# Stacked high and low parts for the scores of layers 4 and 6, and their odd units by ACT, DVE and GpSimd

## The chip, the core and the metric

The kernel runs on one core of a Trainium2 chip. The metric is the device time of one execution in microseconds (us), launch by launch; lower is better. The engines have the names of the profile: PE is TensorE's matmul, PEld its weight load, DVE is VectorE, ACT ScalarE, POOL GpSimd, SP SyncE. Each engine and each DMA queue works its own list of instructions in order and waits on semaphores for the others. PE's clock has two levels, 1.2 and 2.4 GHz; the profile gives the granted clock as a share of the higher one.

## What is computed

A stack of four gated cross-attention layers with a feed-forward block behind each, over `x` of shape (4, 512, 128), with a context of 77 rows a sequence. The program counts attention and feed-forward blocks together, so that the blocks are 0 to 7. Blocks 4 and 6 (here: layers 4 and 6) are attention with 16 heads of 8 channels. From the reference, cut:

```python
def _L2_xattn_ref(x, y, Wq, Wkv, Wo):              # layer 4
    q = (x @ Wq.T).reshape(B, LQ, 16, 8).transpose(0, 2, 1, 3)
    kv = (y @ Wkv.T).reshape(B, LK, 16, 16).transpose(0, 2, 1, 3)
    k, v = jnp.split(kv, 2, axis=-1)
    q, k = _rope(q), _rope(k)
    probs = jax.nn.softmax(jnp.einsum('bhqd,bhkd->bhqk', q, k), axis=-1)
    out = jnp.einsum('bhqk,bhkd->bhqd', probs, v)
    return out.transpose(0, 2, 1, 3).reshape(B, LQ, 128) @ Wo.T
```

Layer 6 is the same with biases, a scale of 8 ** -0.5, a mask and no rotation. Layer 3 is a mixture of eight experts of which each row takes two, layer 5 three cycles of a small coupling network, layer 7 a mixture with all experts computed.

## The kernel before

The four sequences are worked in two pairs; `s` (0 or 1) is the sequence within a pair, and the program is the same for both pairs. `schedule()` writes one list of steps, and every engine goes through that list in order and issues what is its own in each step. So the order of the list is the order of every engine's queue. Matrix products go through the helper `mm` (L773), transposes through `tr` (L814), all ACT work through `f` (L1173); in the trace these lines stand for all of their callers, which are told apart by their tiles. PSUM has six slots: two big ones S0, S1 for scores, T0, T1 for transposes, G0, G1 for the rest.

`small_attention(l, between, fills)` (L166) works layers 0, 4 and 6. A unit is 8 heads times 128 queries of a sequence: (s, hf, t), 16 units, the first eight of sequence 0. In step k the list holds, in this order: what `between[k]` says; scores and `less_max` of unit k; exp of unit k-1; in odd steps the transpose of a head tile (`turn_heads`), in even ones the output projection (`project_tile`); the value product `mix_values` of unit k-3; the transposes `turn_probs` of unit k-2. In layer 4 step 8 does its `between` work at the end and the scores of unit 8 after it, as these are sequence 1.

A unit of layers 4 and 6 passes through the engines like this. `scores` (L859): PE multiplies the queries of 128 rows (all 128 channels, float32) with the block-diagonal keys `kbd` of four heads, 308 columns, twice; in layer 6 two float32r matmuls of an identity with `barred` add the mask. `less_max` (L1597): DVE takes the maximum of each head from PSUM (L1604) and subtracts it into SBUF (L1608). `exp` (L1246): ACT. `turn_probs` (L882, L1261): PE transposes five blocks, ACT copies them to `pT` in two copies. `mix_values` (L893, L1617): PE multiplies with the values, a column of ones beside them gives the sums; DVE takes the reciprocal (L1619) and multiplies (L1620) into `xn`. `turn_heads` and `project_tile` bring that to `x` (L1636) with statistics for the next norm (L1640).

Only layer 0 treats its odd units in another way, set by `by_pool(l, k)` (L672): ACT copies the scores to SBUF (L1241), DVE takes the maximum from there, GpSimd subtracts (L1473), and ACT's exp waits for GpSimd.

Ahead of the units: `project_context(l, s)` (L1091, L1426, L1841) makes keys and values of a sequence. PE projects, DVE rotates or adds the bias (L1846 to L1850), GpSimd spreads the 77 key columns to 16 x 77 with a mask of heads (L1430), DVE copies the values (L1853). `project_queries(l, s)` (L1105, L1860) does the queries: PE, then in layer 4 three DVE instructions (L1864, L1868, L1870). In layer 4 both contexts are made in the expert stage ahead (steps 16 and 17 of `between`, L363), the queries of sequence 0 in step 33 of it, those of sequence 1 in step 8 of the attention; in layer 6 context and queries of sequence 0 at the end of layer 5's loop (n = 20), of sequence 1 in step 6.

The expert rows of layer 3 come back by way of DRAM. `row_out` (L1816) copies a tile of rows out of PSUM by DVE, `send_rows` (L1293) stores groups of them from ACT's queue, `rows_back(s)` (L1456) gathers them with eight indirect DMAs on GpSimd's queue, and `combine(s)` (L1823) adds them to `x` by DVE. For sequence 1 `rows_back` stands in step 0 and `combine` in step 6 of layer 4's attention:

```python
small_attention(4, {0: (lambda: do("rows_back", 1),),
                    6: (lambda: do("combine", 1), lambda: norm_stats(4, 1)),
                    7: (lambda: norm_apply(4, 1),),
                    8: (lambda: norm_turn(4, 1), lambda: do("project_queries", 4, 1, turn(), turn())),
```

Layer 7 already splits float32 operands into a float32r high part, copied by ACT, and a low part, the difference by DVE (`split_tokens`, `split_weights`, tile `parts`, L1765, L1770).

## Time and profile before

| what | us |
|---|---|
| runs of the kernel before | 1414.2, 1418.81, 1424.22 |
| their median | 1418.81 |
| span of the profiled execution | 1422.1 |
| PE busy in that span | 1311.4 (92%) |
| DVE, ACT, POOL busy | 759.2, 704.6, 205.3 |
| chain that ended last, share by engine | PE 75%, DVE 11%, ACT 5%, POOL 3% |
| mean granted PE clock | 0.968 |

The profiled execution has no time of its own beside its span; the span lies 3.3 above the median of the runs and within them. Busy time of an engine is an average over all stages. The chain goes back from the last instruction, at each step to what released it. Matmul ends are modelled, so the pace of PE is read from the starts. Layer 4 of the first pair begins at 441 us and layer 6 at 552; the second pair does the same 696 us later.

### The profile page before, as it was taken

To read this page: it belongs to the slowest core of one execution; us is meant where nothing else is said; L and a number is where in the kernel's file an instruction comes from. 1 tells how busy PE (TensorE), PEld (TensorE's weight loads), DVE (VectorE), ACT (ScalarE), POOL (GpSimd) and SP (SyncE) were. 2 spreads that over 40 slices of the span, in tenths; PEclk is the share of its full clock that TensorE was granted. 3 is DMA by queue.
4 is the path that set the end of the run, shared out by engine and by line. 5 is a ranking of instruction groups with operands and counts; after the bars stand their busy time and mean duration, and the time that the engine had idled before them with its cause. 6 is when DMAs were issued, how large, how long until landed. Compare 5 with 4: busy or idle time off the path is not lost.

```text
span 1422.1 us, 23276 instructions
## 1 busy us (share of the span) xinstructions
PE 1311.4 (92%) x8544; PEld 1082.2 (76%) x8544; DVE 759.2 (53%) x2099; ACT 704.6 (50%) x1486; POOL 205.3 (14%) x195
## 2 busy tenths in 40 slices
PE   6898899999988988999988989999999989899998
PEld 4696577778986766879966866777788967587898
DVE  6575544565417647744257825545643366576532
ACT  4563455555534354445457535555554335545453
POOL 1054100002142001000012610000203220010000
PEclk9899999999999899999999999999999979999999
DMA  7000000004483100000000000000228530000000
GB/s 275 1 1 1 1 1 1 1 1 162 119 291 108 57 1 0 6 1 16 1 16 1 1 1 1 1 1 1 73 90 270 165 139 0 1 1 2 0 9 8
DMA packets 30381, 64.87 MB, mean 46 GB/s; under 512 B 3358, under 2 KB 19008, under 8 KB 29504
## 3 DMA queue, kind: packets, MB, share of 16 engines
q1 hardware_dynamic: 15728, 49.56, 10.0%
q10 hardware_dynamic: 12496, 9.62, 2.1%
q0 software_dynamic: 2048, 4.20, 0.9%
q8 instruction: 72, 1.18, 0.3%
q14 instruction: 37, 0.30, 0.1%
HBM read 54.33 MB, written 9.04 MB: 45 GB/s over the span
## 4 chain that ended last, share of the span: by engine, by line
PE 75%; DVE 11%; ACT 5%; POOL 3%; issue 3%; DMA 3%; SPq 0%; DVEq 0%; POOLq 0%; ACTq 0%
PE psum L773 65%; PE psum L814 10%; DVE xn L1540 1%; ACT arenaB L1173 1%; POOL rows_dram L1453 1%; POOL arenaA L1461 1%; DMA arenaA<-rows_dram 1%; POOL rs L1415 1%; ACT arenaA L1173 1%; DMA rows_dram<-xn,row_at 1%; DVE arenaA L1891 1%; DVE nmax L1604 1%; DVE arenaC L1592 1%; DVE x L1826 1%; ACT probs L1173 1%
## 5 line engine op out<-in xcount | busy, mean ns | idle before, releaser
L1173 ACT ACTIVATE arenaB<-psum 128x512 f32<-128x512 f32 x448 | 167.9, 426 | 102.7 <-PE psum L814 101.3
L1173 ACT ACTIVATE arenaA<-psum,vec 128x512 f32<-128x512 f32 (+1 forms) x208 | 125.6, 614 | 157.9 <-PE psum L773 157.2
L773 PE MATMUL psum<-arenaD,arenaB 128*128 128x128 f32 (+2 forms) x1440 | 188.6, 280 | 7.3 <-ACT arenaB L1173 7.3
L773 PE MATMUL psum<-moe,arenaA 128*128 128x128 f32 x1504 | 187.5, 280 | 3.3 <-DVE gt L1713 1.6
L773 PEld LDWEIGHTS psum<-moe,arenaA 128*128 128x128 f32 x1504 | 181.1, 196 | 8.4 <-issue 3.8
L1173 ACT ACTIVATE probs<-probs,nmax 128x589 f32<-128x589 f32 x128 | 100.8, 788 | 173.6 <-DVEq L1687 173.5
L773 PEld LDWEIGHTS psum<-arenaD,arenaB 128*128 128x128 f32 (+1 forms) x1440 | 175.3, 195 | 12.8 <-ACT arenaB L1173 11.7
L1684 DVE CUSTOM_DVE_ANT_0 probs<-psum,shift 128x589 f32<-128x589 f32 x128 | 98.7, 771 | 150.5 <-PE psum L773 148.9
L814 PE MATMUL psum<-w_first,probs 128*128 128x128 f32 (+2 forms) x1120 | 161.8, 276 | 4.4 <-POOL probs L1479 2.5
L773 PE MATMUL psum<-seen,qh 128*128 128x512 f32 (+1 forms) x512 | 154.4, 423 | 0.0
L1415 POOL TENSOR_TENSOR rs<-ve,half_power 128x4 f32<-128x4 f32 x36 | 37.4, 1039 | 809.4 <-DVE ve L1522 805.6
L814 PEld LDWEIGHTS psum<-w_first,probs 128*128 128x128 f32 (+2 forms) x1120 | 132.5, 145 | 24.7 <-issue 19.0
L773 PEld LDWEIGHTS psum<-seen,qh 128*128 128x128 f32 x512 | 87.8, 191 | 64.2 <-issue 64.2
L1173 ACT ACTIVATE probs<-probs 128x616 f32<-128x616 f32 x96 | 68.8, 717 | 61.8 <-DVE probs L1608 53.1
L1173 ACT ACTIVATE arenaA<-psum 128x512 f32<-128x512 f32 (+2 forms) x130 | 57.2, 448 | 81.6 <-PE psum L773 40.8
L1661 DVE SCALAR_TENSOR_TENSOR x<-psum,gt,x 128x128 f32<-128x128 f32 x128 | 36.0, 344 | 110.7 <-PE psum L773 110.7
L773 PEld LDWEIGHTS psum<-arenaA,arenaB 128*128 128x128 f32 (+1 forms) x640 | 78.1, 192 | 9.7 <-issue 9.2
L773 PE MATMUL psum<-arenaA,arenaB 128*128 128x128 f32 (+1 forms) x640 | 83.7, 278 | 0.0
L773 PE MATMUL psum<-parts 128*128 128x512 f32 x336 | 83.4, 398 | 0.0
L1604 DVE TENSOR_REDUCE nmax<-psum 128x8 f32<-128x616 f32 x80 | 63.7, 796 | 35.1 <-PE psum L773 35.1
L1695 DVE TENSOR_SCALAR probs<-probs,rsum 128x589 f32<-128x589 f32 x128 | 68.1, 532 | 4.5
L773 PEld LDWEIGHTS psum<-parts 128*128 128x128 f32 x336 | 61.2, 188 | 11.7
(230 smaller groups left out, 1998.5 us busy)
## 6 DMA issues: line engine op xcount, KB each, us to landing
moe<-in_w_moe_dram SPq DMA_DIRECT2D x60, 512.0 KB, 5.4
moe<-in_w_moe_dram SPq DMA_DIRECT2D x2, 4096.0 KB, 12.8
moe<-in_w_folds_dram SPq DMA_DIRECT2D x3, 1024.0 KB, 11.2
outs_dram<-arenaC ACTq DMA_DIRECT2D x8, 384.0 KB, 5.5
rows_dram<-arenaB SPq DMA_DIRECT2D x2, 960.0 KB, 13.7
arenaA<-rows_dram SPq DMA_DIRECT2D x2, 768.0 KB, 5.4
arenaA<-rows_dram ACTq DMA_DIRECT2D x2, 768.0 KB, 9.9
w_l<-in_w_l_dram ACTq DMA_DIRECT2D x1, 1500.0 KB, 14.1
```

The costliest lines, as they stand in the source:

```text
L773: return nc.tensor.matmul(out, lhsT, rhs, start=start, stop=stop, skip_group_check=shared)
L814: return nc.tensor.transpose(out, in_, ident[0:p, 0:p])
L1173: return nc.scalar.activation(out, in_, func, **kw)
L1415: nc.gpsimd.tensor_tensor(rs[:, s, int(again), :], ve[:, s, int(again), :], half_power[:, 0:NT], ALU.pow)\
L1453: nc.gpsimd.indirect_dma_start(dram[f"rows{s}"], bass.IndirectOffsetOnAxis(ap=row_at[:, s, n:n + 1], axis=0), xn[:, s, n % NT, :], None).t ...
L1461: nc.gpsimd.indirect_dma_start(back[s][:, 128 * n:128 * n + 128], None, dram[f"outs{s}"], bass.IndirectOffsetOnAxis(ap=row_at[:, s, n:n + ...
L1540: last = v.tensor_scalar(xn[:, s, t, :], x[:, s, t, :], mv[:, s, t, 0:1], rs[:, s, r, t:t + 1], ALU.subtract, ALU.mult)
L1592: v.tensor_tensor(qn[0:p, n % 2, :].rearrange("p (h d) -> p h d", h=16), slot(i, 1024, p).rearrange("p (h d) -> p h d", h=16), hn[0:p, 2 + ...
L1604: v.tensor_reduce(nmax[:, k % 4, :], sc, AX, ALU.max, negate=True).then_inc(*unit_max.mark(l, s, hf, t))
L1661: last = v.scalar_tensor_tensor(x[:, s, t, :], slot(i, 128, at=128 * t), gt[:, s, 7, E * t + e:E * t + e + 1], x[:, s, t, :], ALU.mult, AL ...
L1684: v.tensor_tensor_reduce(row_probs[k % 4], slot(i, 589), shift1[:, s, t, h:h + 1].broadcast_to([128, 589]), 1.0, 3.0e38, ALU.add, ALU.min, ...
L1695: v.tensor_scalar(row_probs[k % 4], row_probs[k % 4], rsum[:, k % 4, 1, 0:1], None, ALU.mult)\
```

## The change

Four things change, all for layers 4 and 6. The queries are split into a high part (float32r, rounded by an ACT copy) and a low part (the difference, by DVE), and the keys likewise by DVE. A head group of 64 channels has its high query part on one half of the 128 partitions and the low part on the other, so that one matmul contracts over both; the keys of a half of the heads stand on both halves of the partitions, as high and as low, so that the scores of four heads are two float32r matmuls (`part` 0 and 1) of 308 columns that add up in PSUM. For that the key weights are laid out twice (256 columns), GpSimd's spreading goes over 4 x 8 x 77 elements, and a step `stack_queries` comes behind `project_queries`. Second, `by_pool` holds for the odd units of every layer. Third, `project_context(6, 0)` moves from n = 20 to n = 18. Fourth, tiles move: values of sequence 0 and the key scratch go into `probs`, the mask too, the stacked keys into the place of `arenaD`, the stacked queries into that of `qh` and `kh`, the unstacked queries into `arenaC` and `arenaA`. `keys_split` guards the scratch: sequence 1's keys of a layer are not split before GpSimd has spread those of sequence 0.

```diff
-        ("twist", 128), ("cos", 512), ("sin", 512), ("block", 16), ...
+        ("twist", 128), ("cos", 512), ("sin", 512), ("block", 8), ...
...
-               31: (...), 33: (lambda: do("project_queries", 4, 0, turn(), turn()),)}
+               31: (...), 33: (lambda: do("project_queries", 4, 0, turn(), turn()), lambda: do("stack_queries", 4, 0))}
...
-                        8: (..., lambda: do("project_queries", 4, 1, turn(), turn())),
+                        8: (..., lambda: do("project_queries", 4, 1, turn(), turn()), lambda: do("stack_queries", 4, 1)),
...
+        if n == 18:
+            do("project_context", 6, 0, gen(), big())
         if n == 20:
-            do("project_context", 6, 0, gen(), big())
             do("project_queries", 6, 0, turn(), turn())
+            do("stack_queries", 6, 0)
...
-                        6: (..., lambda: do("project_queries", 6, 1, gen(), turn())),
+                        6: (..., lambda: do("project_queries", 6, 1, gen(), turn()), lambda: do("stack_queries", 6, 1)),
...
         def by_pool(l, k):
-            return l == 0 and k % 2 == 1
+            return k % 2 == 1
@@ scores (PE) @@
-                    pe.wait_ge(*(rotated.at(l, s) if l == 4 else reader_did("q", l, s)))
+                    pe.wait_ge(*low_part.at("q", l, s))
...
                     for r in range(2):
-                        h = 4 * (2 * hf + r)
-                        last = mm(slot(i, 4 * KEYS, at=512 * r), rot[s][:, 0, t * 128:(t + 1) * 128],
-                                  kbd[s][:, h:h + 4, :].rearrange("p j k -> p (j k)"), stop=l == 4, shared=l == 6)
+                        for part in range(2):
+                            a = (4 * part + 2 * hf + r) * 4 * KEYS
+                            last = mm(slot(i, 4 * KEYS, at=512 * r), query_parts[:, s, hf, t * 128:(t + 1) * 128],
+                                      key_stack[s][:, a:a + 4 * KEYS], start=part == 0, stop=part == 1 and l == 4, shared=l == 6)
@@ project_context (PE) @@
-                last = mm(slot(i, KEYS), W[wk], cT)
-                if l == 4:
-                    last = mm(slot(i, KEYS, at=KEYS), W[wkr], cT)
+                for turned, w in enumerate((wk, wkr) if l == 4 else (wk,)):
+                    for half in range(2):
+                        last = mm(slot(i, KEYS, at=KEYS * (2 * turned + half)), W[w][:, 128 * half:128 * half + 128], cT)
@@ stack_queries (ACT) @@
+            def stack_queries(l, s):
+                act.wait_ge(*rotated.at(l, s))
+                for half in range(2):
+                    rows_of = slice(64 * half, 64 * half + 64)
+                    last = f(query_parts[rows_of, s, half, :], query_temp[l, s][rows_of, 0, :], ACT.Copy)
+                last.then_inc(*high_part.mark("q", l, s))
@@ project_context (GpSimd) @@
-                pool.wait_ge(*reader_did("kv", l, s))
-                nc.gpsimd.tensor_tensor(kbd[s], rot[s][:, 1, 0:KEYS].unsqueeze(1).broadcast_to([128, 16, KEYS]),
-                                        W["block"].unsqueeze(2).broadcast_to([128, 16, KEYS]), ALU.mult)\
+                pool.wait_ge(*keys_split.at(l, s))
+                nc.gpsimd.tensor_tensor(key_stack[s].rearrange("p (n h k) -> p n h k", n=4, h=8),
+                                        key_temp[1].unsqueeze(2).broadcast_to([128, 4, 8, KEYS]),
+                                        W["block"].unsqueeze(1).unsqueeze(3).broadcast_to([128, 4, 8, KEYS]), ALU.mult)\
                     .then_inc(*heads_ready.mark(l, s))
@@ project_context (DVE), behind the rotation or the bias over two halves @@
+                dve.wait_ge(*free[i].at("kv", l, s))
+                if (l, s) != (4, 0):
+                    dve.wait_ge(*heads_ready.at(*((l, 0) if s else (4, 1))))
+                link(v.tensor_copy(high.bitcast(F32R), kk))
+                v.tensor_tensor(low.bitcast(F32R), kk, high, ALU.subtract).then_inc(*keys_split.mark(l, s))
@@ stack_queries (DVE) @@
+            def stack_queries(l, s):
+                dve.wait_ge(*high_part.at("q", l, s))
+                for half in range(2):
+                    of, to = slice(64 * half, 64 * half + 64), slice(64 - 64 * half, 128 - 64 * half)
+                    last = v.tensor_tensor(query_parts[to, s, half, :], query_temp[l, s][of, 0, :],
+                                           query_parts[of, s, half, :].bitcast(F32), ALU.subtract)
+                last.then_inc(*low_part.mark("q", l, s))
```

## Rows read from the trace of the kernel before

**Rows 1.** Timeline, layer 4, sequence 1: start, us, engine, line, tiles, count.

```profile
489.12 1.20 PE L773 MATMUL psum<-arenaD,kh 128*128 128x308 f32 x4
...
490.16 0.30 PE L814 MATMUL psum<-w_first,xn 128*128 128x128 f32 x1
...
492.03 1.20 PE L773 MATMUL psum<-arenaD,kh 128*128 128x308 f32 x4
```

**Rows 2.** Timeline, layer 6, step 6 and the start of step 7.

```profile
567.77 0.34 PE L773 MATMUL psum<-ctx_pad,w_l 128*128 128x77 f32 x2
...
573.12 1.20 PE L773 MATMUL psum<-arenaD,qh 128*128 128x308 f32 x4
...
573.85 0.23 DVE L1620 TENSOR_TENSOR xn<-psum,rsum 128x64 f32<-128x64 f32 x1
...
574.45 0.28 PE L814 MATMUL psum<-w_first,xn 128*128 128x128 f32 x1
```

**Rows 3.** Groups by line and form: count, busy us, mean ns, idle before, releaser.

```profile
L1608 DVE TENSOR_TENSOR probs<-psum,nmax 128x616 f32<-128x616 f32 x80 | 64.0, 800 | 2.7
L1604 DVE TENSOR_REDUCE nmax<-probs 128x8 f32<-128x616 f32 x16 | 12.2, 760 | 5.0 <-ACT probs L1173 4.8
L1173 ACT ACTIVATE probs<-psum 128x616 f32<-128x616 f32 x16 | 10.9, 682 | 7.2 <-PE psum L773 7.2
L1173 ACT ACTIVATE probs<-probs 128x616 f32<-128x616 f32 x96 | 68.8, 717 | 61.8 <-DVE probs L1608 53.1 <-POOL probs L1473 8.4
L1473 POOL TENSOR_TENSOR probs<-probs,nmax 128x616 f32<-128x616 f32 x16 | 19.5, 1216 | 10.2 <-DVE nmax L1604 10.2
L1430 POOL TENSOR_TENSOR arenaD<-kh,w_l 128x1232 f32<-128x1232 f32 x4 | 9.1, 2264 | 11.1 <-DVE kh L1850 10.6 <-DVE kh L1848 0.5
L1173 ACT ACTIVATE parts<-seen 128x512 fp32r<-128x512 f32 x4 | 2.5, 620 | 0.0
L1765 DVE TENSOR_TENSOR parts<-seen,parts 128x512 fp32r<-128x512 f32 x4 | 2.8, 692 | 4.3 <-ACT parts L1173 4.3
L1848 DVE TENSOR_TENSOR kh<-kh 128x77 f32<-128x77 f32 x2 | 0.6, 301 | 0.1
L1848 DVE TENSOR_TENSOR qh<-qh 128x77 f32<-128x77 f32 x2 | 0.5, 243 | 0.1
```

**Rows 4.** Timeline, start of layer 4, sequence 0, up to the combine.

```profile
440.73 0.28 DVE L1821 COPY arenaC<-psum 128x128 f32<-128x128 f32 x1
440.87 2.34 PE L773 MATMUL psum<-arenaD,qh 128*128 128x308 f32 x8 [0.62 <-DVE qh L1870]
...
443.96 1.02 POOL L1461 DMA_INDIRECT arenaA<-outs_dram,row_at  x1 [12.13 <-DMA outs_dram<-arenaC]
...
446.04 0.75 ACT L1173 ACTIVATE arenaB<-psum 128x512 f32<-128x512 f32 x2
...
446.84 1.33 PE L773 MATMUL psum<-arenaD,arenaB 128*128 128x72 f32 x10
...
452.84 0.95 POOL L1461 DMA_INDIRECT arenaA<-outs_dram,row_at  x1 [0.30 <-issue]
...
455.46 2.31 DVE L1826 SCALAR_TENSOR_TENSOR x<-arenaA,plc,x 128x128 f32<-128x128 f32 x8 [1.01 <-DMA arenaA<-outs_dram,row_at]
```

**Rows 5.** Timeline, layer 4: three places where PE starts after a wait.

```profile
461.96 0.48 PE L814 MATMUL psum<-w_first,xn 128*128 128x128 f32 x1 [3.90 <-DVE xn L1620]
...
476.56 2.34 PE L773 MATMUL psum<-arenaD,kh 128*128 128x308 f32 x8 [1.51 <-DVE kh L1870]
...
496.94 0.33 PE L814 MATMUL psum<-w_first,xn 128*128 128x128 f32 x1 [0.83 <-DVE xn L1620]
```

**Rows 6.** Windows of 1.5 us: busy by engine, PE clock, DMA share, GB/s.

```profile
404.50:406.00 1.50, 0.64 (x2) 0.29 (x2) 0.00 (x0) 0.12 (x1) 0.00 (x0) 0.50 1.16 330
...
410.50:412.00 1.50, 1.50 (x15) 1.50 (x15) 0.29 (x1) 0.63 (x2) 1.20 (x2) 0.97 0.00 0
...
473.00:474.50 1.50, 1.50 (x3) 0.34 (x1) 0.69 (x1) 0.00 (x0) 0.00 (x0) 0.50 0.00 0
```

More of the change, by code:

```diff
@@ L41 @@
 W_MOE = [("fc", 4096), ("pj", 4096)]
-W_L2 = [("wq2", 128), ("wqr2", 128), ("wk2", 128), ("wkr2", 128), ("wv2", 128), ("wo2", 128),
+W_L2 = [("wq2", 128), ("wqr2", 128), ("wk2", 256), ("wkr2", 256), ("wv2", 128), ("wo2", 128),
         ("cw1", 128), ("cw2", 128), ("cw3", 128), ("cw4", 128), ("gw1", 64), ("gw2", 32), ("gw3", 128),
-        ("twist", 128), ("cos", 512), ("sin", 512), ("block", 16), ("before", 64), ("earlier", 128), ("ones", 128), ("gate1", 8)]
-W_L3 = [("wq3", 128), ("wk3", 128), ("wv3", 128), ("wo3", 128), ("gate3", 8)]
+        ("twist", 128), ("cos", 512), ("sin", 512), ("block", 8), ("before", 64), ("earlier", 128), ("ones", 128), ("gate1", 8)]
+W_L3 = [("wq3", 128), ("wk3", 256), ("wv3", 128), ("wo3", 128), ("gate3", 8)]
 W_GROUPS = [("first", W_FIRST), ("second", W_SECOND), ("rest0", W_REST0), ("l2", W_L2), ("l3", W_L3)]
@@ L49 @@
         ("bq1", 8), ("bk1", 8), ("bv1", 8), ("vb3", 1), ("br3", 8), ("cb1", 1), ("cb2", 1), ("cb3", 1), ("cb4", 1), ("gb1", 1),
-        ("gb2", 1), ("gb3", 1), ("ar", 1), ("qb3", 1), ("kb3", 1), ("b1_3", 32), ("g", 8), ("steps", 4), ("places", 16)]
+        ("gb2", 1), ("gb3", 1), ("ar", 1), ("qb3", 1), ("kb3", 2), ("b1_3", 32), ("g", 8), ("steps", 4), ("places", 16)]
 ROWS = [("b2_3", 128)]
@@ L447, in signal @@
             return signals[name]
+        F32R = mybir.dt.float32r
         W = {}
@@ L473, in program @@
         eps = sb("eps", [128, 1])
-        mask = sb("mask", [128, NT * KEYS], I32)
         barred = sb("barred", [128, NT, 4 * KEYS], mybir.dt.float32r)
@@ L500, in program @@
         arenaB = sb("arenaB", [128, 5 * L])
-        arenaD = sb("arenaD", [128, 5120])
+        with nc.sbuf_tensor("arenaD", [128, 5120], F32) as arenaD:
+            pass
+        key_parts = sb("key_parts", [128, 5120], mybir.dt.float32r)
+        values_b = sb("values_b", [128, 720])
         probs = sb("probs", [128, 4464])
+        mask = probs[:, 3696:3696 + NT * KEYS].bitcast(I32)
         nmax = sb("nmax", [128, 4, 8])
         rsum = sb("rsum", [128, 4, 2, 8])
-        qh = sb("qh", [128, 2, L])
-        kh = sb("kh", [128, 2, L])
+        with nc.sbuf_tensor("qkh", [128, 4 * L], F32) as qkh:
+            pass
+        query_parts = sb("query_parts", [128, 2, 2, L], mybir.dt.float32r)
+        qh, kh = [qkh[:, 2 * L * n:2 * L * n + 2 * L].rearrange("p (i q) -> p i q", i=2) for n in range(2)]
         cross1 = sb("cross1", [128, H1, 128])
@@ L519, in program @@
             pass
-        parts_all = sb("parts", [128, 8 * L], mybir.dt.float32r)
+        parts_all = sb("parts", [128, 8 * L], F32R)
         psum = ctx.enter_context(nc.psum_tensor("psum", [128, 8 * 512], F32))
@@ L548, in program @@
         hid_after = arenaC[:, 0:4 * L].rearrange("p (f q) -> p f q", f=FT)
-        F32R = mybir.dt.float32r
         def parts_at(a):
@@ L633, in program @@
         heads_ready = signal("heads_ready")
+        keys_split = signal("keys_split")
         mean_ready = signal("mean_ready")
@@ L1842, in project_context @@
                 dve.wait_ge(*filled[i].at("kv", l, s))
-                rt = rot[s]
-                kk = rt[:, 1, 0:KEYS]
+                kk, turned = [key_temp[0][:, 2 * n:2 * n + 2, :] for n in range(2)]
+                high, low = [key_temp[1][:, 2 * n:2 * n + 2, :] for n in range(2)]
+                if (it[0], l, s) != (0, 4, 0):
+                    dve.wait_ge(*keys_split.value(4 * it[0] + NS * (l // 6) + s))
                 if l == 4:
-                    v.tensor_tensor(kk, slot(i, KEYS), W["cos"][:, 0:KEYS], ALU.mult)
-                    link(v.tensor_tensor(rt[:, 1, 128:128 + KEYS], slot(i, KEYS, at=KEYS), W["sin"][:, 0:KEYS], ALU.mult))
-                    v.tensor_tensor(kk, kk, rt[:, 1, 128:128 + KEYS], ALU.add).then_inc(*free[i].mark("kv", l, s))
-                else:
-                    v.tensor_scalar(kk, slot(i, KEYS), V("kb3"), None, ALU.add).then_inc(*free[i].mark("kv", l, s))
+                    cos, sin = [W[n][:, 0:KEYS].unsqueeze(1).broadcast_to([128, 2, KEYS]) for n in ("cos", "sin")]
+                    v.tensor_tensor(kk, slot(i, 2 * KEYS).rearrange("p (n k) -> p n k", n=2), cos, ALU.mult)
+                    link(v.tensor_tensor(turned, slot(i, 2 * KEYS, at=2 * KEYS).rearrange("p (n k) -> p n k", n=2), sin, ALU.mult))
+                    v.tensor_tensor(kk, kk, turned, ALU.add).then_inc(*free[i].mark("kv", l, s))
+                else:
+                    for half in range(2):
+                        last = v.tensor_scalar(kk[:, half, :], slot(i, KEYS, at=KEYS * half), V("kb3", half), None, ALU.add)
+                    last.then_inc(*free[i].mark("kv", l, s))
+                dve.wait_ge(*free[i].at("kv", l, s))
[3 more added lines that the diff above has]
+                v.tensor_tensor(low.bitcast(F32R), kk, high, ALU.subtract).then_inc(*keys_split.mark(l, s))
                 dve.wait_ge(*filled[n].at("val", l, s))
@@ L1873, in project_queries @@
                         .then_inc(*free[j].mark("q", l, s))
+                    dve.wait_ge(*free[j].at("q", l, s))
+                    dve.sem_inc(*rotated.mark(l, s))
+            def stack_queries(l, s):
+                dve.wait_ge(*high_part.at("q", l, s))
+                for half in range(2):
+                    of, to = slice(64 * half, 64 * half + 64), slice(64 - 64 * half, 128 - 64 * half)
+                    last = v.tensor_tensor(query_parts[to, s, half, :], query_temp[l, s][of, 0, :],
+                                           query_parts[of, s, half, :].bitcast(F32), ALU.subtract)
+                last.then_inc(*low_part.mark("q", l, s))
             def global_net(s, part, i):
```

38 lines of the change are left out of this document (20 added, 18 removed).

## The prediction

> **What bounds the kernel now.** I read the page first: its chain that ended last is three quarters PE, so matmul time counts where PE sets the pace, and other engines count where PE waits for them. The change touches the attention of layers 4 and 6 alone, so the timeline of those stages came next, then the groups by form for the price of each operation, then the clock in short windows.
>
> Layer 4, second sequence [rows 1]: the score matmuls of a unit start at 489.12 us, the next PE work at 490.16, the next unit's scores at 492.03. A unit lasts 2.9 us, PE runs without a gap, and the scores take 1.04 of it: two matmuls of 308 columns, two passes each, 0.26 a pass. PE is the bound there. In layer 6 the scores start at 573.12 and other PE work at 574.45 [rows 2], 1.33, of which 0.29 are the two float32r matmuls that add the mask, 0.145 each.
>
> The first sequence of layer 4 is different. Its scores start at 440.87 [rows 4]. GpSimd begins the eight row gathers of the MoE layer at 443.96 and the last at 452.84; each takes 0.95, so its queue is free at 453.79. DVE starts to add the rows to x (combine) at 455.46. PE then stands still for 3.9 until 461.96 [rows 5], because DVE, busy with that sum, is late with a softmax division. So what PE does from 446.84 to about 458 lies beside the gathers, and the gathers cost nothing there today.
>
> **The change part by part.**
>
> *Scores.* A unit becomes four float32r matmuls of 308 columns. At the mask's price [rows 2] that is 4 x 0.145 = 0.58 instead of 1.04, 0.46 less. Bounds: 0.13 each (half a present pass) saves 0.52; 0.26 each, if weight loads are not hidden behind matmuls this short, saves nothing. I take 0.145, the nearest row, since the mask's matmuls load a weight each too. It counts only in steps in which PE sets the pace: some seven in the second half of each layer, 3.2 a layer. The way of an odd unit is now ACT copy 0.68, DVE maximum from SBUF 0.76, GpSimd 1.22, ACT exp 0.72 [rows 3], 3.4 without a wait. Its transposes come two units later, some 6 us after its scores, so this fits. ACT carries 0.34 more a unit (0.75 of probability copies, 0.72, 0.34 and half a head copy), DVE 0.4 less (half of a subtraction of 0.80), both under the new pace of 2.45. DVE's relief ends PE's wait for a division near the end of layer 4, 0.8 [rows 5], and I take the same for layer 6.
>
> *Query split.* Before the first scores of each sequence stand two new ACT copies and two new DVE subtractions: 2 x 0.62 + 2 x 0.69 and hand-overs, 2.75 us (the layer-7 splits in rows 3 have as many columns). There are four places in a pair of sequences:
> (4,0): the scores move from 440.87 to 443.6. DVE does the last row copy, at 440.73 today [rows 4], after its subtractions, so the store of the expert rows and with it the gathers start 2.75 later.
> (4,1): PE waits today for DVE's last rotation before the scores at 476.56, idle 1.51 [rows 5]; the split is on the path in full, +2.75.
> (6,0): 0 to 2.75. The context matmuls that stood just before the queries move two steps ahead and give some back; I take the middle, 1.4.
> (6,1), step 6 of layer 6: DVE gets a second key addition, a key copy and a key subtraction (0.3 each at most, by the key sums in rows 3), a wait of 1.24 for ACT, and subtractions of 1.38: 3.5, of which some 0.8 falls into its present gaps. Behind them in its queue stand the maximum and subtraction of unit 6, a projection, and the softmax division that PE waits for. That division ends 6.3 after the step's start today (567.77 to 574.08 [rows 2]), then 9.0; PE, which comes to it after 6.7 today and 0.2 earlier then, loses 2.5.
>
> *Keys.* The GpSimd product is twice as wide, 2 x 2.26 = 4.5 us [rows 3]. For layer 4 it runs while PE waits for rows by DMA until about 405 [rows 6] (in the first window PE is busy 0.64 of 1.5), so I cost it, and DVE's wait for it, at nothing; without that cover it would be 2.3 a pair. In layer 6 it ends about when the split queries do. The further key matmuls are below 0.3 a place and lie in the sums above.
>
> One row bears on DVE beside GpSimd: the key sum of sequence 1 (into kh), with both inputs in SBUF, took 0.30, that of sequence 0 (into qh) 0.24 [rows 3]; the first began while GpSimd still read SBUF. The Trainium skill (SBUF — State Buffer, Who interferes with whom) says that a DVE instruction with two SBUF inputs and a GpSimd instruction that reads SBUF shut each other out for a whole instruction. By that rule the split subtractions of (6,1) would wait for the end of the 4.5 us product, an estimate of 1.4 more a pair; by the row it is 0.06. I use the row.
>
> *The wait that decides.* GpSimd works its queue in order, and in the program the gathers of step 0 stand ahead of the subtraction of unit 1, which is now GpSimd's. So unit 1 waits until all eight are issued. Behind it ACT's queue holds exp of unit 1, then the probability copies of unit 0, then the rest; PE's queue stops at the value matmul of unit 0. Step by step [rows 4]: the gathers start at 443.96 + 2.75 = 446.7 and free GpSimd 9.83 later, 456.5. Then 1.2 for the subtraction, 0.7 for exp, 0.75 for two copies, 0.2 of hand-overs: PE's value matmul of unit 0 starts at 459.4 instead of 446.84. PE, whose four score units are done by 448, has then idled some 11 us.
>
> Now the clock. In the window from 404.5, in which PE starts again after a wait for DMA, it stood at 0.50 (1.2 GHz), and only from 410.5 at 0.97 [rows 6]. So I let the first 5.5 us after 459.4 run at half. From the value matmul of unit 0 to that of unit 2 PE has two units' work, 4.9 at full clock; 5.5 us at half do 2.75 of it, the rest takes 2.1: it starts at 467.0, and DVE is done with it at 468.9. Only then, by its order, DVE turns to the combine, today at 455.46: 13.4 late. From there to PE's next start 6.5 pass as today (455.46 to 461.96), to 475.4, PE again idle some 3.5; and, as today, the stretch until the queries of sequence 1 are done runs at half clock (0.50 still in the window from 473 [rows 6]): 14.6 to the scores of unit 8, plus 2.75. That is 492.7 instead of 476.56, 16.2 late. PE was idle just before, so I add 1.3 for scores at half clock.
>
> *Sum for a pair of sequences.* Layer 4: 16.2 + 1.3 - 3.2 - 0.8 = +13.5. Layer 6: 1.4 + 2.5 - 3.2 - 0.8 = -0.1. Nothing later swallows it, since PE leads on. Two pairs: +26.8 on the profiled span of 1422.1, 1448.9. The median of the runs is 3.3 below that span, so 1445.
>
> **Rivals.**
>
> *R1, the clock stays.* The same wait, but PE's idle time before 475.4 is short enough to leave 2.4 GHz, the 14.6 become some 9.6, the 1.3 falls away: 6.3 less a pair, 1445 - 12.6 = 1432. For: by my sum that idle is 3.5, today 3.9. Against: after the 3.9 the clock was low for more than 11 us [rows 5, 6].
>
> *R2, not slower: the wait lies beside the gathers anyway.* Today's path of this stretch runs through the gathers and the combine, not through PE. If the late units can be made good beside them, the combine starts at 455.46 + 2.75, and a pair pays 2.75 + 2.75 - 3.2 - 0.8 - 0.1 = +1.4: 1421, and down to 1408 if the 0.46 counts in 14 more steps a pair. It decides at the combine: if that starts before 460, R2 holds. Against: in DVE's order the divisions of units 0 to 2 stand ahead of the combine, and they need PE.
>
> *R3, the matmuls give nothing.* If float32r matmuls of 308 columns take 0.26 each, 0.46 x 14 a pair is gone, +13: 1458. For: such short ones never follow each other four in a row today. Against: the mask's two.
>
> **How the numbers follow.** Forecast 0.47, R1 0.25, R2 0.18, R3 0.10. The predicted time is the forecast's, 1445. The range goes down into R2 and up to R3, 1412 to 1458. About 1%, 14 us, is what a measurement of this kernel can tell from no change: faster is below 1404.6, slower above 1433. Slower is nearly all of the forecast, half of R1 and R3, 0.70. Faster is the lower tail of R2, 0.05. The rest, 0.25, is the same.
>
> **What would show it.** Right: GpSimd's first subtraction of layer 4 comes straight after the eighth gather; ACT's exp waits for GpSimd some 10 us in each pair and PE stands still as long; from the layer's first scores to the combine it is 10 to 13 us more; scores of a unit take 0.55 to 0.6 and units of the second half 2.45. Wrong: a subtraction of unit 1 ahead of the gathers or between them, a PE gap below 5 us there, or units of the second half as long as now because ACT's copies come late.

## The result, and the profile after

The changed kernel takes 1470.05 us (median of 4 runs, 1469.98 to 1472.64) beside 1421.51 for the kernel before (median of four runs, of which the table of the time before has three): a ratio of 1.0347, 95% interval 1.0304 to 1.0389. The forecast was slower, 1445, with 1458 as the upper end: the sign was right, the size about half of the 48.5 us.

The profile's first lines (span; busy time, share and instructions of each engine; granted PE clock in 40 slices):

```profile
span 1468.2 us, 23421 instructions
...
PE 1306.2 (89%) x8568; PEld 1089.7 (74%) x8568; DVE 764.6 (52%) x2103; ACT 734.9 (50%) x1534; POOL 260.8 (18%) x227
...
PEclk9899999999996798999999999999999869989999
```

The span grew by 46.1 while PE's busy time fell by 5 (1311.4 before): the time is in waits and in the clock. To find where, I took the start of DVE's maximum of units 0, 8 and 14 in both layers from the timelines, and the forecast for each stretch from its own steps (the end of layer 6, behind its unit 14, is left out; forecast -1.2):

| stretch, one pair of sequences | before (pair 1, 2) | after | more | forecast |
|---|---|---|---|---|
| layer 0's first unit to layer 4's | 369.2, 367.6 | 370.5, 369.4 | +1.3, +1.8 | +2.75 |
| layer 4, unit 0 to 8 | 35.7, 36.4 | 48.6, 50.5 | +13.0, +14.1 | +13.4 |
| layer 4, unit 8 to 14 | 15.4, 16.0 | 16.0, 16.2 | +0.7, +0.2 | -1.5 |
| layer 4's unit 14 to layer 6's unit 0 | 60.6, 60.3 | 65.3, 65.7 | +4.6, +5.4 | +0.1 |
| layer 6, unit 0 to 8 | 23.8, 23.7 | 29.3, 29.4 | +5.5, +5.6 | +2.5 |
| layer 6, unit 8 to 14 | 18.6, 18.6 | 17.0, 17.0 | -1.6, -1.6 | -2.8 |

So the wait that was to decide came as forecast, and some ten us a pair came from the other rows. The timeline of the changed kernel at these places (start, duration, engine, line, operation, idle time before it and what ended that):

```profile
442.24 2.42 PE L782 MATMUL psum<-key_parts,query_parts 128*128 128x308 f32 x8 [3.33 <-DVE query_parts L1907]
...
445.26 1.02 POOL L1479 DMA_INDIRECT arenaA<-outs_dram,row_at  x1 [14.77 <-DMA outs_dram<-arenaC]
...
454.14 0.95 POOL L1479 DMA_INDIRECT arenaA<-outs_dram,row_at  x1 [0.30 <-issue]
455.12 1.23 POOL L1491 TENSOR_TENSOR probs<-probs,nmax 128x616 f32<-128x616 f32 x1
456.38 0.72 ACT L1183 ACTIVATE probs<-probs 128x616 f32<-128x616 f32 x1 [8.96 <-POOL probs L1491]
...
457.80 2.41 PE L782 MATMUL psum<-probs,arenaB 128*128 128x72 f32 x10 [7.97 <-ACT arenaB L1183]
...
466.55 3.02 DVE L1844 SCALAR_TENSOR_TENSOR x<-arenaA,plc,x 128x128 f32<-128x128 f32 x8
...
473.75 0.48 PE L823 MATMUL psum<-w_first,xn 128*128 128x128 f32 x1 [3.89 <-DVE xn L1638]
...
490.89 2.42 PE L782 MATMUL psum<-key_parts,query_parts 128*128 128x308 f32 x8 [4.23 <-DVE query_parts L1907]
...
561.06 1.27 POOL L1462 TENSOR_TENSOR x<-x,gbias 128x512 f32<-128x512 f32 x1 [1.23 <-DVE xn L1558]
561.43 1.00 DVE L1877 CAST probs<-probs 128x154 fp32r<-128x154 f32 x1
...
563.73 1.10 PE L782 MATMUL psum<-arenaA,w_l 128*128 128x256 f32 x4 [1.53 <-DVE probs L1881]
...
569.68 1.39 DVE L1907 TENSOR_TENSOR query_parts<-arenaA,query_parts 64x512 fp32r<-64x512 f32 x2 [1.39 <-ACT query_parts L1183]
571.13 0.94 PE L782 MATMUL psum<-key_parts,query_parts 128*128 128x308 f32 x4 [2.76 <-DVE query_parts L1907]
...
590.24 4.34 POOL L1447 TENSOR_TENSOR key_parts<-probs,w_l 128x2464 fp32r<-128x2464 f32 x1 [0.84 <-DVE probs L1878]
...
593.12 2.70 DVE L1907 TENSOR_TENSOR query_parts<-arenaA,query_parts 64x512 fp32r<-64x512 f32 x2 [1.39 <-ACT query_parts L1183]
...
598.37 0.33 PE L823 MATMUL psum<-w_first,xn 128*128 128x128 f32 x1 [3.80 <-DVE xn L1638]
```

Read against [rows 4, 5]: GpSimd's first subtraction stands straight behind the eighth gather, ACT waited 8.96 for it, PE 7.97 for ACT. The combine starts at 466.55 instead of 455.46. PE's next wait, 3.89, is as long as the 3.90 before, and unit 8 comes at 490.89 instead of 476.56. In layer 6, PE waits 1.53 for the value products behind the key split, 2.76 for the query split of (6,0), and 3.80 for a softmax division behind the query split of (6,1). That split took 2.70 where (6,0)'s took 1.39, while GpSimd's key product ran until 594.58: the first of its two subtractions alone took 2.00, until 595.12. The windows of the stretch from unit 0 to 8 and of two stretches behind such waits (columns as in [rows 6], the clock third from the end):

```profile
443.68:492.32 48.64, 30.15 (x142) 25.29 (x142) 21.77 (x54) 16.54 (x32) 13.62 (x13) 0.64 0.26 99
573.00:577.00 4.00, 3.27 (x14) 3.27 (x15) 2.81 (x5) 0.58 (x1) 0.00 (x0) 0.50 0.00 0
598.40:601.40 3.00, 3.00 (x17) 2.95 (x17) 1.04 (x3) 0.37 (x1) 1.21 (x1) 0.60 0.00 0
```

In the two stretches behind waits, PE runs at or near 1.2 GHz (0.50).

### The profile page after: what moved, and what is told of

The parts are those of the page before. It is cut to its first block, busy times and chain, and to the rows that moved or that the text cites. A ratio compares the mean times of both kernels' runs of the same rounds, so it can differ in the third digit from the quotient of the medians.

```text
span 1468.2 us, 23421 instructions
## 1 busy us (share of the span) xinstructions
PE 1306.2 (89%) x8568; PEld 1089.7 (74%) x8568; DVE 764.6 (52%) x2103; ACT 734.9 (50%) x1534; POOL 260.8 (18%) x227
## 4 chain that ended last, share of the span: by engine, by line
PE 70%; DVE 13%; ACT 6%; issue 4%; POOL 4%; DMA 3%; SPq 0%; DVEq 0%; ACTq 0%; POOLq 0%
PE psum L782 60%; PE psum L823 9%; DVE xn L1558 2%; ACT arenaB L1183 1%; DMA arenaA<-rows_dram 1%; ACT probs L1183 1%; POOL arenaA L1479 1%; ACT arenaA L1183 1%; POOL rs L1432 1%; DVE nmax L1622 1%; POOL rows_dram L1471 1%; DVE query_parts L1907 1%; DVE arenaA L1928 1%; DMA rows_dram<-xn,row_at 1%; DVE x L1844 1%
## 5 line engine op out<-in xcount | busy, mean ns | idle before, releaser
L782 PE MATMUL psum<-moe,arenaA 128*128 128x128 f32 x1504 | 183.6, 276 | 3.3 <-DVE gt L1731 1.6
L782 PEld LDWEIGHTS psum<-moe,arenaA 128*128 128x128 f32 x1504 | 177.1, 192 | 8.3 <-issue 3.8
L823 PE MATMUL psum<-w_first,probs 128*128 128x128 f32 (+2 forms) x1120 | 166.5, 281 | 7.7 <-ACT probs L1183 3.4
L823 PEld LDWEIGHTS psum<-w_first,probs 128*128 128x128 f32 (+2 forms) x1120 | 136.0, 148 | 29.2 <-issue 18.9
L782 PE MATMUL psum<-seen,qkh 128*128 128x512 f32 (+1 forms) x512 | 154.4, 423 | 0.0
L1432 POOL TENSOR_TENSOR rs<-ve,half_power 128x4 f32<-128x4 f32 x36 | 37.5, 1041 | 649.7 <-DVE ve L1540 645.6
L782 PEld LDWEIGHTS psum<-seen,qkh 128*128 128x128 f32 x512 | 87.8, 191 | 64.2 <-issue 64.2
L782 PE MATMUL psum<-arenaD,arenaB 128*128 128x128 f32 (+1 forms) x800 | 103.3, 278 | 0.0
L1183 ACT ACTIVATE arenaA<-psum 128x512 f32<-128x512 f32 (+2 forms) x130 | 57.1, 448 | 80.0 <-PE psum L823 40.3
L782 PEld LDWEIGHTS psum<-arenaD,arenaB 128*128 128x128 f32 (+1 forms) x800 | 95.2, 192 | 0.0
L1491 POOL TENSOR_TENSOR probs<-probs,nmax 128x616 f32<-128x616 f32 x48 | 58.4, 1216 | 174.1 <-DVE nmax L1622 174.1
L782 PE MATMUL psum<-key_parts,query_parts 128*128 128x308 f32 x256 | 61.8, 375 | 22.7 <-DVE query_parts L1907 20.7
```

The lines of the kernel that those rows point to most:

```text
L782: return nc.tensor.matmul(out, lhsT, rhs, start=start, stop=stop, skip_group_check=shared)
L823: return nc.tensor.transpose(out, in_, ident[0:p, 0:p])
L1183: return nc.scalar.activation(out, in_, func, **kw)
L1432: nc.gpsimd.tensor_tensor(rs[:, s, int(again), :], ve[:, s, int(again), :], half_power[:, 0:NT], ALU.pow)\
L1491: nc.gpsimd.tensor_tensor(pr, pr, nmax[:, k % 4, :].unsqueeze(2).broadcast_to([128, 8, KEYS]), ALU.add)\
```

## The experiments

**The two halves of the change.** Three kernels: the detour (ACT copy, GpSimd subtraction) taken from layer 4's first sequence alone; taken out of both layers (the split alone, measured twice); and put into the kernel before (the detour alone). Each ratio, here and below, is to runs of the kernel before taken beside the kernel, with medians from 1419.9 to 1422.4.

```diff
 def by_pool(l, k):
-    return k % 2 == 1
+    return k % 2 == 1 and not (l == 4 and k < 8)   # no detour in the first half
+    return l == 0 and k % 2 == 1                   # the split alone
# in the kernel before: the detour alone
-    return l == 0 and k % 2 == 1
+    return k % 2 == 1
```

> The changed kernel with the odd units of layer 4's first sequence subtracted by DVE from PSUM again, as before the change; everything else as changed. My theory (GpSimd's eight gathers stand ahead of unit 1's subtraction, and that is the price that decides): the way from the layer's first scores to the scores of unit 8, 48.65 us in the changed kernel and 35.69 before it, falls to about 38.4 (35.7 and the split's 2.75), since only the split is left; that is some 10 a pair and 20 in all: 1450 us. Rival (the late scores and the half clock after them cost it, whoever subtracts): this stretch stays above 46 and the time above 1464.

> The changed kernel without the detour in layers 4 and 6 (split queries and keys alone; ACT, DVE and GpSimd treat the units as before the change). If the detour cost something only at the gathers, this is at most 3 us from the run that leaves it out in the first sequence of layer 4 alone, near 1450. If ACT's copies and DVE's later maxima are what eats the saved score time in the second halves (28.2 us from unit 8 to the end of layer 4 instead of the 24.8 that I had forecast), units there come down to 2.45 and another 3 a half come back: 1440 or less. If DVE, with its subtractions back, is what limits there, units get longer than with the detour (above 2.75): 1455 or more.

> The split alone once more, word for word, beside the others on one chip. In runs whose code is the same there, the first half of layer 4 took between 34.4 and 40.4 us, so I ask how far two studies of one kernel differ: 1444.6 before, I expect 1441 to 1447, and the first half of layer 4 between 35 and 40. If it is outside, differences of a few us between my runs mean nothing.

> The kernel before the change with the detour alone: odd units of layers 4 and 6 copied by ACT, subtracted by GpSimd, with the old float32 scores and no split. My theory: the wait behind the gathers comes whole, without the split's shifts: 13 to 14 a pair from the first scores of layer 4 to the combine, so 20 to 27 over the kernel before. The rival, in which the wait needs the later start of the gathers: below 10 over it.

Without the detour in the first half: 1451.1 (ratio 1.0211, 1.0167 to 1.0256), unit 0 to 8 of layer 4 in 37.3 and 36.3 instead of 48.6 and 50.5. My theory had 1450 and 38.4. (Of the 25.6 us that the two stretches gave back the total shows 19; in front of layer 6 and in its first half this kernel took 1.4 and 2 more a pair.) The split alone: 1444.6 (1.0170, 1.0125 to 1.0214), again 1447.3 (1.0193, 1.0156 to 1.0229). The detour alone: 1445.8 (1.0168, 1.0125 to 1.0210), with unit 0 to 8 in 46.1 and 45.9, 10 more than before, and 1.3 more in the first half of layer 6; from the first scores to the combine it took 25.7 instead of 14.6, 11 more where I had expected 13 to 14. Its timeline:

```profile
454.29 0.95 POOL L1461 DMA_INDIRECT arenaA<-outs_dram,row_at  x1 [0.30 <-issue]
455.27 1.22 POOL L1473 TENSOR_TENSOR probs<-probs,nmax 128x616 f32<-128x616 f32 x1
456.52 0.72 ACT L1173 ACTIVATE probs<-probs 128x616 f32<-128x616 f32 x1 [9.11 <-POOL probs L1473]
...
457.94 2.41 PE L773 MATMUL psum<-arenaD,arenaB 128*128 128x72 f32 x10 [8.67 <-ACT arenaB L1173]
```

The chain through the gathers stands there without any split. In the first half of layer 4 the detour is the cause. But the split, for which the forecast's own terms without DVE's relief give +3 a pair (2.75 + 2.75 + 1.4 + 2.5 - 2 x 3.2), costs 22 to 26 us in all too, and that is what the forecast missed. By the table's stretches the split alone has +5 to +6 in front of layer 6 (66.6 and 65.3) and +5 to +6 in that layer's first half (29.6 and 29.0). The second half of layer 4 is no longer with DVE's subtractions back than with the detour (units 8 to 14: 14.5 and 15.2 against 16.0 and 16.2).

The stretch from unit 0 to 8 varies between kernels with the same code in it. Nine profiles of kernels with the split and no detour there, two pairs each, give 34.3 to 40.3, 37.4 on average, 1.4 over before (forecast +2.75). Two windows each of the split alone and of the kernel with the key product early show what goes with it:

```profile
442.81:478.99 36.18, 25.93 (x142) 22.70 (x141) 24.09 (x58) 13.93 (x28) 8.76 (x9) 0.79 0.36 136
1150.00:1184.43 34.43, 24.00 (x142) 20.82 (x141) 24.11 (x59) 13.82 (x28) 8.75 (x9) 0.85 0.38 144
```

```profile
443.61:483.89 40.28, 28.57 (x142) 24.09 (x141) 24.18 (x59) 13.91 (x28) 8.74 (x9) 0.72 0.33 122
1150.05:1187.57 37.52, 27.43 (x142) 23.11 (x141) 24.09 (x58) 13.90 (x28) 8.73 (x9) 0.74 0.35 132
```

The same 142 matmuls, with the clock from 0.72 to 0.85 (0.68 to 0.85 in all nine profiles): of the 5.9 us between the longest and the shortest, 4.6 are longer busy time of PE. Differences of a few us between two totals below are therefore read from the stretch, not from the median.

**The query split of layer 6's second sequence.** On the split alone: the context and key product two steps earlier; or the split issued one step later than the queries.

```diff
# the key product early
+  4: (lambda: do("project_context", 6, 1, gen(), big()),), 5: (lambda: norm_turn(6, 1),),
-  6: (lambda: do("project_context", 6, 1, gen(), big()), lambda: do("project_queries", ...), lambda: do("stack_queries", 6, 1)),
+  6: (lambda: do("project_queries", ...), lambda: do("stack_queries", 6, 1)),
# the split late
+  6: (lambda: do("project_context", 6, 1, gen(), big()), lambda: do("project_queries", ...)),
+  7: (lambda: do("stack_queries", 6, 1),),
```

> The split alone (no detour), with the context matmuls, key split and GpSimd key product of sequence 1 in layer 6 two steps earlier, so that the 4.34 us product no longer lies beside DVE's query subtractions. If the two shut each other out (the subtractions took 2.70 there, 1.39 in the other places), the subtractions take 1.39, PE's wait of 3.81 for DVE's division falls to about 2.0 (the key work of DVE, some 1.5 with its waits, has left the step too), and unit 0 to unit 8 of layer 6 (29.64 and 28.97 with the split alone, 23.8 before the change) falls by 2 to 4: 1437 to 1440 in all. If the 2.70 have another cause, the subtractions stay at 2.70 and the time within 2 of 1444.6.

> The split alone (no detour) with the query split of (6,1) issued a step later than the queries, so that DVE does the maximum, subtraction and division of that step before it and doesn't wait for ACT in between. If the softmax division behind the split is what PE waits 3.81 for, that wait falls below 1.5, and it doesn't come back a step later by more than 1; unit 0 to unit 8 of layer 6 falls by 3 to 5: 1435 to 1439. If DVE is simply full there, the wait moves to the next division: 1442 to 1446.

With the product early, its timeline has the subtractions alone, at 1.38:

```profile
577.27 4.34 POOL L1447 TENSOR_TENSOR key_parts<-probs,w_l 128x2464 fp32r<-128x2464 f32 x1 [1.76 <-DVE probs L1878]
...
584.99 1.38 DVE L1907 TENSOR_TENSOR query_parts<-arenaA,query_parts 64x512 fp32r<-64x512 f32 x2 [1.39 <-ACT query_parts L1183]
...
588.92 0.33 PE L823 MATMUL psum<-w_first,xn 128*128 128x128 f32 x1 [2.48 <-DVE xn L1638]
```

PE's wait fell from 3.81 to 2.48, unit 0 to 8 of layer 6 from 29.6 and 29.0 to 26.3 and 27.0, as the expectation has it if DVE and GpSimd shut each other out (a fall of 2 to 4; the wait itself was expected at 2.0). The total, 1444.1 (1.0173, 1.0143 to 1.0203), did not fall: in its profile the first half of layer 4, with its code as it was, took 40.3 and 37.5 at the low clock shown above, instead of 36.2 and 34.4. With the split late, unit 0 to 8 took 24.9 both times, one more than before the change: of the 3.81, 1.3 went with the product early, the rest with the order of DVE's queue (the split comes behind the product here too, and takes 1.38). Total 1439.1 (1.0146, 1.0105 to 1.0187). Its timeline shows that the wait did not come back:

```profile
585.56 1.38 DVE L1907 TENSOR_TENSOR query_parts<-arenaA,query_parts 64x512 fp32r<-64x512 f32 x2 [1.13 <-ACT query_parts L1183]
...
587.00 0.83 PE L782 MATMUL psum<-key_parts,query_parts 128*128 128x308 f32 x4 [0.45 <-DVE query_parts L1907]
```

**The context and queries of (6,0).** In the changed kernel, the context back at step 20 of the cycle; on the split alone, the queries at step 19; on the split with (6,1) subtracted late, the context at step 14, and then the queries at step 19 as well.

```diff
-        if n == 18:
+        if n == 20:            # context late, or n == 14: context earlier
             do("project_context", 6, 0, gen(), big())
-        if n == 20:
+        if n == 19:            # queries early, behind norm_turn(6, 0)
             do("project_queries", 6, 0, turn(), turn())
             do("stack_queries", 6, 0)
```

> The changed kernel with the context matmuls and key split of (6,0) put back just ahead of that sequence's queries. From the last score unit's end in layer 4 to the first scores of layer 6 the changed kernel took 52.05 us, before it 47.5. If the early place costs the difference (PE waits there 1.53 for DVE's value products, and DVE's key cast took 1.00 beside GpSimd), about 2 a pair come back: 1466. If the late place then pays the key split in the open, as the 2.75 of the query split, it is the same or up to 4 slower.

> The split alone (no detour), with the queries of (6,0) and their split one cycle step earlier, so that PE has two more cycle steps to run while ACT and DVE split. If the 2.76 us that PE waits for the split there are the step that I costed at half (1.4), the wait goes, the stretch from unit 14 of layer 4 to layer 6's first scores (66.6 and 65.3 with the split alone, 60.6 before the change) falls by 3, and since PE's idle time goes with it the clock of the first units may stay up and give another 1 to 2: 1436 to 1439. If the split only delays DVE's work for the cycle instead, which PE needs next, nothing is gained: 1443 to 1446.

> The split alone with (6,1) subtracted a step later, and besides the context matmuls and key split of (6,0) four cycle steps earlier (step 14 instead of 18), where neither DVE's normalisation nor GpSimd's bias sum lies beside them. From unit 14 of layer 4 to the first scores of layer 6 it was 65.7 both times without this. If the key work in the crowded steps costs what is there beyond the query split's 2.76 (PE's wait of 1.6 for the value products and the half clock after it), the stretch falls to 63.3 to 63.8 and the time by 4, to 1435. If the key work costs PE the same wherever it stands (6 more short matmuls and a wait in the cycle's chain), it stays within 1 and the time at 1439.

> As the run before, with the queries of (6,0) and their split one cycle step earlier as well. Tried by itself that gained nothing, since DVE's and ACT's split then delayed the cycle's sums, and the key work lay there too. If the key work was what filled those steps, the stretch falls to 61 to 62.5 now, and the time to 1431 to 1433. If the split costs its 2.76 through DVE's queue wherever it stands, it is that of the run before within 2.

Context late: 1476.0 (1.0377, 1.0330 to 1.0423), no faster. PE waits 4.07 there instead of 1.53 and 2.76 apart: the query subtractions now lie beside the key product, which runs until 568.98, and take 2.69. The stretch is 1 shorter, and layer 6's first half 2 longer. Queries early: 1444.0 (1.0187, 1.0157 to 1.0217), nothing gained: PE's 2.76 for the split went, two waits of 0.94 and 0.70 for DVE came in the cycle and at the scores, and the stretch stayed at 65.9 both times. PE was idle less in it (13.6 and 13.7 us, against 14.9 to 17.2 in the split alone), but its matmuls took longer (52.1 and 52.3 us at a granted clock of 0.92, against 49.4 to 50.9 at 0.93 to 0.97). Behind it units 0 to 3 of layer 6 ran at 1.00 and took 7.9, where the split alone has 0.72 to 0.83 and 8.5. Context at step 14: 1436.0 (1.0099, 1.0067 to 1.0132), but the stretch stays at 66.2 and 65.2, so this was a miss; with the queries early too 1436.7 (1.0106, 1.0067 to 1.0146) and 65.6 both times, a miss again. What took the place of the waits that went stands in the timeline of the kernel with the context at step 14:

```profile
542.59 4.33 POOL L1447 TENSOR_TENSOR key_parts<-probs,w_l 128x2464 fp32r<-128x2464 f32 x1 [22.12 <-DVE probs L1878]
...
543.93 3.13 DVE L1926 TENSOR_SCALAR arenaA<-arenaA,scaled,gl 128x256 f32<-128x256 f32 x1
...
548.04 2.47 PE L782 MATMUL psum<-qkh,w_l 128*128 128x256 f32 x4 [4.20 <-DVE qkh L1934]
```

An instruction of DVE that takes 0.41 elsewhere took 3.13 and ended 0.14 after GpSimd's product; PE, in a chain through DVE there, waited 4.20.

**The product in pieces, the split in halves, the detour again.** Each on top of the one before, the first on the context at step 14.

```diff
-  nc.gpsimd.tensor_tensor(key_stack[s]..., key_temp[1]..., W["block"]..., ALU.mult)
+  for n in range(4):
+      last = nc.gpsimd.tensor_tensor(key_stack[s]...[:, n], key_temp[1][:, n:n + 1, :]..., W["block"]..., ALU.mult)
# then the split in halves: ACT's copies and DVE's subtractions each
+  for c in range(2):
+      cols = slice(256 * c, 256 * c + 256)
# with PE's scores waiting for half t // 2; and then the detour away from the gathers
+  return k % 2 == 1 and not (l == 4 and k < 8)
```

> The run with the context four steps earlier, with GpSimd's key product written as four instructions of a quarter each (1.1 us) instead of one of 4.3. There, DVE's modulation of the cycle, which takes 0.41 elsewhere, took 3.13 and ended with the product, and PE waited 4.20 behind it. If DVE is shut out for a whole GpSimd instruction, it gets in after a quarter: that instruction takes at most 1.5, PE's wait falls to 2.2 or less, the stretch from unit 14 of layer 4 to layer 6's first scores (66.2 and 65.2) falls by 2 to 3.5, and the time from 1436 to about 1431. If it is shut out until GpSimd has nothing queued, or was late for another reason, the 3.13 and the 1436 stay.

> As the run before, with the query split done in two halves of 256 columns at all four places, so that PE's first scores wait for the first half alone. If the split is a chain of hand-overs that PE waits for in full (2.76 at (6,0), the same inside the 4.2 at (4,1)), about 1.2 goes at three places of each pair: 7 less, 1424 to 1427. If DVE's fixed time for an instruction eats it (each then has half the columns), 1430 to 1432.

> As the run before, with the detour back in layer 6 and in the second half of layer 4, where no gathers stand in GpSimd's queue. If the detour relieves DVE where DVE sets the pace, it gains 2 to 4; by my reading of the runs so far (detour there: 1451.1 against 1444.6 without) it costs 3 to 7, since GpSimd's subtraction and ACT's copy lengthen the way of an odd unit and shut DVE out: 1428 to 1433.

In pieces, 1434.3 (1.0092, 1.0067 to 1.0118); the timeline:

```profile
544.98 4.98 POOL L1448 TENSOR_TENSOR key_parts<-probs,w_l 128x616 fp32r<-128x616 f32 x4 [22.20 <-DVE probs L1879]
...
546.32 1.20 DVE L1927 TENSOR_SCALAR arenaA<-arenaA,scaled,gl 128x256 f32<-128x256 f32 x1
...
548.80 1.31 DVE L1927 TENSOR_SCALAR arenaA<-arenaA,scaled,gl 128x256 f32<-128x256 f32 x1
...
548.93 0.84 PE L782 MATMUL psum<-qkh,w_l 128*128 128x256 f32 x2 [2.70 <-DVE qkh L1935]
...
551.08 1.22 PE L782 MATMUL psum<-qkh,w_l 128*128 128x256 f32 x2 [1.31 <-DVE qkh L1935]
```

DVE now gets in after a piece, so the exclusion lasts one GpSimd instruction. But it is shut out twice instead of once, PE's 4.20 became 2.70 and 1.31 (expected 2.2 or less), and the stretch (65.9, 64.8) stays. The mechanism was right, the gain expected from it was not there. The split in halves: 1435.7 (1.0106, 1.0079 to 1.0133), no difference. Its four subtractions take 1.74 instead of 1.39; PE waits 1.80 instead of 2.76 at (6,0), and then 2.38 for the cycle behind it. With the detour back away from the gathers: 1435.2 (1.0108, 1.0079 to 1.0138), neither gain nor cost; my reading of the earlier runs (1451.1 with it, 1444.6 and 1447.3 without) had it at a cost of 3 to 7. Some 2 a pair of that difference lay in layer 6's first half (31.3 against 29 to 29.6); with the query split of (6,1) late this half takes 24.4 with the detour and 24.8 without. No version came below the kernel before.

**What a shorter score is worth.** On the split alone, two of the four score matmuls of a unit left out (the product with the low halves of the keys).

```diff
-  for part in range(2):
+  for part in range(1):
...
-  stop=part == 1 and l == 4
+  stop=l == 4
```

> The split alone (no detour) without the product with the low halves of the keys: two float32r matmuls a unit are left out instead of four being run. It asks what a shorter score is worth. If PE sets the pace in the second halves, a unit loses another 0.3 there: units 8 to 14 fall by 1.9 in layer 4 (from 14.5 and 15.2) and in layer 6 (from 16.8). If DVE sets the pace in layer 4 (busy 3.9 of 4.0 us at its end), units 8 to 14 stay there within 0.5 and fall in layer 6 alone. In all 1434 to 1441.

It took 1451.1 (1.0224, 1.0196 to 1.0251): with less to compute, 4 to 6.5 slower than the split alone (each of its runs, 1449.4 to 1452.2, lies above all eight of that one, 1440.3 to 1448.7). Unit 8 to 14 of layer 4 did not fall (14.9 and 14.8), that of layer 6 by 0.7 (16.1) instead of 1.9. The timeline of units in layer 4, second sequence, and the window of unit 0 to 8 in the first:

```profile
490.95 0.52 PE L782 MATMUL psum<-key_parts,query_parts 128*128 128x308 f32 x2
...
493.58 0.54 PE L782 MATMUL psum<-key_parts,query_parts 128*128 128x308 f32 x2
...
494.57 1.33 PE L782 MATMUL psum<-values_b,arenaB 128*128 128x72 f32 x10 [0.23 <-ACT arenaB L1183]
...
496.20 0.52 PE L782 MATMUL psum<-key_parts,query_parts 128*128 128x308 f32 x2
```

```profile
444.11:484.51 40.40, 30.86 (x126) 25.77 (x125) 24.08 (x58) 14.09 (x28) 8.74 (x9) 0.60 0.33 122
```

A unit takes 2.63 and 2.62 here. In the split alone, with twice the score matmuls, it takes the same:

```profile
487.35 0.81 PE L782 MATMUL psum<-key_parts,query_parts 128*128 128x308 f32 x4
...
489.98 0.83 PE L782 MATMUL psum<-key_parts,query_parts 128*128 128x308 f32 x4
```

2.63 from one to the next. With the shorter scores PE waits for ACT's copy of the turned probabilities instead: that is the floor under a unit in layer 4, not DVE's queue as I had offered (DVE was busy 2.29 and 2.18 us of these two units). The copy in turn waits for PE's transposes, which stand behind the value product of the unit before; the scores lie beside it. And in the first half of layer 4 the clock stood at 0.60; unit 0 to 8 took 40.4 both times, 10 us more over the two pairs than in the first profile of the split alone. That leaving matmuls out lowered the clock is not shown by this one kernel.

## Why the prediction was right or wrong

*The deciding wait: right in its steps.* "From the layer's first scores to the combine it is 10 to 13 us more": it was 9.7 (24.31 instead of 14.59), just under. PE waited 4.23 for the query split of (4,1) instead of 1.51, as forecast (+2.75). Unit 0 to 8 became 13.0 and 14.1 longer, forecast 13.4; that it lies so close is in part luck, as in the first pair the way to the combine grew 1 less and the way from there to unit 8 0.5 more than forecast. The detour alone gave 10, the split there 1.4; the 1.6 to 2.7 that this lacks lie within the 6 us by which the stretch varies. R1 and R2 fell: behind the 3.89 the clock was low as forecast (0.50 from 473.7 to 481), and the combine came at 466.55, not before 460. R3 fell too: four score matmuls took 0.65, against 0.58 forecast and 1.04 before.

*"(6,0): 0 to 2.75 ... I take the middle, 1.4": failed.* Measured +4.6 and +5.4. The split stood on PE's path in full (2.76), and the key work, costed at next to nothing there, cost the wait of 1.53 and four matmuls instead of two (0.98, at a granted clock of 0.64 there, instead of 0.34 at 1.00): 4.9 together. None of the placements tried later brought the stretch below 64.3, against 60.3 and 60.6 before: another wait for DVE, or slower matmuls, took the place of the wait that went.

*(6,1), 2.5: too small, for a reason that I had rejected.* That DVE and GpSimd shut each other out was weighed at 1.4 a pair and set aside for a row with 0.06. The row [rows 3] was misread: that key sum began at 401.27, 0.20 before the end of GpSimd's product of sequence 0 (399.21 and 2.26), and ended 0.10 after it. It showed how little of the product was left, not how little DVE waits. The subtractions took 1.31 more there, and not beside the product 1.38. The Trainium skill (SBUF — State Buffer, Who interferes with whom) says that a DVE instruction with two SBUF inputs and a GpSimd instruction that reads SBUF shut each other out for the whole of one, and so do GpSimd and a copy, cast or scalar operation of DVE in a two-port mode. Three rows agree: 2.70 for 1.39, the cast's 1.00 for 0.24 (ended 0.10 after GpSimd's bias sum), 3.13 for 0.41; that the cast and the last one, a scalar operation, ran in such a mode no row shows. From the step's start to PE's next start it was +3.35, 0.85 over the forecast. Two terms were not in the sum at all: behind the wait of (6,0) the first units of layer 6 ran at half clock (+1.0 until step 6), and behind that of (6,1) the next (+1.2).

*"It counts only in steps in which PE sets the pace: some seven", 3.2 a layer: failed.* In layer 4 the first two units at low clock cost 1.5, as forecast (1.3), but the next four saved 0.2 each instead of 0.46 (10.76 us from PE's start to start instead of 11.57); in layer 6 six units saved 1.6 instead of 2.8. That PE ran without a gap before said that it was the bound, not how far below it the next one lies: 0.26 a unit in layer 4, 2.63 instead of 2.89. The kernel without half of the score matmuls shows this floor.

*"DVE's relief ends PE's wait", 0.8 a layer: failed.* At the end of layer 4 PE waited 0.50 and 1.00 for divisions, where 0.83 stood before.

Of the ten us a pair that the forecast lacks, 5 lie in front of layer 6, 3 in its first half, 1 in its second and 2 in layer 4's second half; the start of layer 4, 1 to 1.5 below its forecast, takes a little of that away. PE's wait for the split at that start grew as forecast (3.33 instead of 0.62); the stretch ahead of it, 369.2 and 367.6 before, took 372.3 and 366.8 in the detour alone with the same code, so the 1 to 1.5 say nothing.

*What stays open.* Why the first half of layer 4 falls on a clock between 0.68 and 0.85 in kernels with the same code there was not settled, nor whether a cheaper place for the work of (6,0) exists.

## What to carry to other kernels

When a gain per unit is multiplied by the number of units, look first for the next bound and how far below it lies: here it swallowed about half of the saving (0.2 of 0.46 was left in layer 4). When work moves to an engine, read that engine's queue in program order at that place (eight gathers stood ahead, 10 us) and price every long instruction on GpSimd as time in which DVE may be shut out. A piece of work put into a chain that runs through three engines cost its time at each place that was tried here, and PE's idle time was paid a second time in the clock (1.0 and 1.2 us behind the two waits of layer 6).

## What the hardware showed that I had not expected

The kernel with fewer matmuls was slower: with half of the scores left out the granted clock in layer 4's first half was 0.60 instead of 0.68 to 0.85, and the total 4 to 6.5 us higher. GpSimd's product of 2464 columns kept its 4.33 us whether DVE waited or not, and in four pieces, with DVE in between, took 4.98. DVE's instructions held up so ended 0.10 (the cast), 0.14 (the scalar operation) and 0.54 us (the subtraction) after GpSimd's; by themselves they take 0.24, 0.41 and 0.69. Float32r matmuls of 308 columns, four in a row at full clock, took 0.16 each.
